# Sparse expert blocks started while tokens are still being routed

## The chip, the cores and the metric

The kernel runs on the 8 cores of one Trainium2 chip, all with the same program. Each core has two of the 16 sequences (4096 tokens of 1024 features) and all weights; the cores exchange nothing. The metric is the time of one execution on the device, in microseconds (us), of the slowest core.

## The reference

One layer, in float32. A running mean over time of the normalised, modulated input is added to the input; its normalised, modulated form `h` is routed to 2 of 8 experts per token, and what they give, weighted, is added.

```python
mod = (_silu(c) @ wmod).reshape(16, 6, 1, -1)
sa, ca, ga, sb, cb, gb = (mod[:, i] for i in range(6))
ga = (2 * (ga >= 0) - 1) * jnp.maximum(jnp.abs(ga), 0.25)   # gb likewise
h = _layernorm(x) * (1 + ca) + sa
x = x + ga * causal_mean(h)            # softmax over equal scores, lower triangle
h = _layernorm(x) * (1 + cb) + sb
probs = softmax(h @ gate_w.T)          # [tokens, 8]
w, sel = top_k(probs, 2)
x = x + gb * sum_e comb[:, e] * (h @ expert_w[e].T + expert_b[e])
```

Here x is [16, 2048, 1024], expert_w [8, 1024, 1024].

## The kernel before, in words

**Modulation.** TensorE forms the six modulation vectors for both sequences at once (`mod`, 16 steps of six products); they stay in SBUF.

**First stage.** The core's tokens are 32 tiles of 128 rows: 64 steps of time of one sequence and the same 64 of the other. A tile i goes through: load and statistics (`stats1`), scaling (`spread`), two products with the lower triangle into the two banks `acc`, which also hold the sum over all earlier tiles (`p_tri`), the eviction `evict` to `x1`, and two products with the rest of the triangle (`p_lo`). `x1` goes to `out` in HBM. Then statistics of `x1` (`stats2`), one square root for both tiles in work (`sqrt`, `root`), `norm` on ScalarE, `scale` on VectorE, `shift` on POOL: that is `h1`, stored to `h1s` in HBM. TensorE flips it (`flip`, 8 transposes of 128x128), ScalarE copies the result (`copies`), TensorE forms the `logits`, VectorE picks the two best (`pick`), a small product with a strict triangle (`rank`) gives each row its place in its expert's list, `place` turns that into row numbers, and `enlist` (POOL) writes token number and weight of both choices into the list `slots` in HBM by two indirect DMAs. The stages of up to three tiles are interleaved in turns of a loop over s; each engine runs its part of the turn in the order in which the program was written. Nothing is reordered at run time.

**Second stage.** After the last tile, `schedule` sorts the list's 128-row blocks by expert, padded to 71 in all (NB), and gives each its list rows (`rowsI`) and weight rows (`widx`). Even-numbered blocks walk through the first half of this order, odd ones through the second half, so that each of the two weight slots in SBUF (`wsl`, WA 2 MB and WB 2.5 MB a slot) changes its expert rarely; where the expert is the one already there, the index lies outside the table and the indirect DMA moves nothing. Per block j: `slots` reads 128 list entries, `gather` the rows of `h1s` (0.5 MB), `turn` flips them, `hcopies` copies, `block` forms 16 products of 128x512 into two of four banks (`ps0`, `ps1`, `ps4`, `ps5`), `base_rows` fetches the rows' present state from `out`, `finish` adds bias, multiplies by the gate row and adds the base, `put` scatters the rows back to `out`. Since two blocks may hold the same token, `base_rows(j)` waits until `put(j-1)` has landed. All six indirect DMAs of a block are issued by POOL, on one software queue. The first two weight slots (experts 0 and 4) are loaded ahead, at the end of the modulation.

**Names in the rows.** L187 and L193 are the products of `cum`, L204 `flip`, L215 `logits`, L223 `rest`, L231 `rank`, L241 `turn`, L261 `block`; L491 the add of the base rows in `finish`; L551 `copies`, L587 `hcopies`; on POOL L643 `base`, L649 `shift`, L656 `enlist`, L668 `slots`, L684 `gather`, L696 `base_rows`, L707 and L720 the two halves of the weights, L729 `put`.

## Time and profile before

| | |
|---|---|
| three runs | 1788.97 us (median), 1658.29 to 1799.27 |
| profiled execution | 1668.96 us; span of its slowest core (6) 1667.4, of the others 1639.7 to 1665.6 |
| busy, share of the span | TensorE 88%, VectorE 42%, POOL 41%, ScalarE 19% |
| chain that ended last | TensorE 72%, DMA 7%, issue 7%, POOL 6%, VectorE 5%, ScalarE 2% |
| DMA | 222.7 MB, mean 134 GB/s; POOL's software queue 134 MB, 25% of the 16 engines' span |

The page is one execution on its slowest core. Its shares are means over three stages that differ, so they say little by themselves; the rows below go by stage. A bracket behind a row of a timeline is the idle time of that engine before it, and what ended it.

### The profile page before, as it was taken

The page shows a single profiled execution, that of the slowest core. Times are in us where ns is not written, and L with a number is a line of the kernel's source. Part 1 is how long each engine was busy: PE and PEld are TensorE (multiplying, and loading weights), DVE is VectorE, ACT ScalarE, POOL GpSimd, SP SyncE. Part 2 cuts the span into 40 slices and gives each one's busy share as a digit, 9 for nine tenths or more (in the row PEclk, how much of TensorE's full clock was granted, in tenths as well). Part 3 has the DMA queues.
Part 4 walks back from the last instruction along what each step waited for, and adds up shares of the span by engine and source line. Part 5 has one row for each costly group of instructions (what it writes and reads, how often), then busy time and mean ns, then how long its engine had stood idle before and what let it go on. Part 6 is the DMA issues. An engine that isn't in the chain of part 4 may idle for free.

```text
span 1667.4 us, 14263 instructions; the slowest of 8 cores (1639.7 to 1667.4 us)
## 1 busy us (share of the span) xinstructions
PE 1465.2 (88%) x4120; PEld 723.8 (43%) x4120; DVE 708.3 (42%) x1416; ACT 323.3 (19%) x472; POOL 679.3 (41%) x558
## 2 busy tenths in 40 slices
PE   5895877777777549999999999999999999999996
PEld 2342444344444324444444444444444444444442
DVE  0105777877778523333332333332433232433332
ACT  0001333344434311111111111111111111111110
POOL 0002445555444334444434444434544434544441
PEclk9786677877777669999999999999999999999998
DMA  7679466755554113333264433355433355333334
GB/s 235 222 240 299 117 114 114 130 114 124 106 131 107 64 51 107 108 114 97 84 241 133 139 101 102 102 181 182 127 100 114 105 187 179 117 122 106 101 90 137
DMA packets 73149, 222.70 MB, mean 134 GB/s; under 512 B 31200, under 2 KB 31328, under 8 KB 68704
## 3 DMA queue, kind: packets, MB, share of 16 engines
q0 software_dynamic: 55440, 134.08, 25.1%
q1 hardware_dynamic: 15616, 65.17, 16.7%
q10 hardware_dynamic: 2016, 22.55, 4.0%
q8 instruction: 34, 0.56, 0.2%
q14 instruction: 43, 0.35, 0.1%
HBM read 462.72 MB, written 71.58 MB: 320 GB/s over the span
## 4 chain that ended last, share of the span: by engine, by line
PE 72%; DMA 7%; issue 7%; POOL 6%; DVE 5%; ACT 2%; ACTq 0%; DVEq 0%; POOLq 0%; SPq 0%
PE ps L261 55%; PE ps L215 6%; PE ps L178 5%; PE ps L241 4%; POOL h L649 4%; DMA wsl<-wmod 2%; DMA hG<-h1s,lt 2%; POOL slots L656 2%; PE ps L204 2%; PE ps L187 2%; ACT hT L551 2%; DMA xt<-x 1%; DMA out<-yb,lt 1%; DVE prod L393 1%; DVE st L333 1%
## 5 line engine op out<-in xcount | busy, mean ns | idle before, releaser
L261 PE MATMUL ps<-wsl,hT 128*128 128x512 f32 x2272 | 990.0, 594 | 3.0 <-DMA wsl<-WA,widx 1.9
L261 PEld LDWEIGHTS ps<-wsl,hT 128*128 128x128 f32 x2272 | 427.0, 191 | 515.1 <-issue 515.0
L482 DVE TENSOR_TENSOR yb<-ps,wsl 128x512 f32<-128x512 f32 x142 | 91.5, 686 | 579.3 <-PE ps L261 493.3
L587 ACT COPY hT<-ps 128x512 f32<-128x512 f32 x142 | 76.4, 589 | 838.8 <-PE ps L241 786.1
L696 POOL DMA_INDIRECT xr<-out,lt x71 | 74.4, 1048 | 349.5 <-DMA out<-yb,lt 349.2
L215 PE MATMUL ps<-gateT_s,hT 128*128 128x8 f32 x512 | 99.5, 332 | 63.3 <-ACT hT L551 56.2
L656 POOL DMA_INDIRECT slots<-vals,posI x64 | 69.5, 1085 | 208.2 <-DVE vals L402 198.0
L720 POOL DMA_INDIRECT wsl<-WB,widx x71 | 94.2, 1326 | 139.2 <-DVE yb L482 117.2
L643 POOL TENSOR_TENSOR xb<-xt,bbc 128x1024 f32<-128x1024 f32 x32 | 75.1, 2348 | 148.5 <-DMA xt<-x 121.5
L491 DVE TENSOR_TENSOR yb<-yb,xr 128x1024 f32<-128x1024 f32 x71 | 87.0, 1226 | 114.2 <-DMA xr<-out,lt 108.2
L178 PE MATMUL ps<-wsl,lhsC 128*128 128x512 f32 x192 | 105.8, 723 | 27.9 <-DMA vals<-vals 14.9
L215 PEld LDWEIGHTS ps<-gateT_s,hT 128*128 128x128 f32 x512 | 97.4, 292 | 70.2 <-issue 70.2
L187 PE MATMUL ps<-xm,triR 128*128 128x512 f32 x128 | 113.1, 1039 | 16.5 <-DVE xm L362 16.5
L241 PE MATMUL ps<-cst,hG 128*128 128x128 f32 x568 | 74.6, 275 | 25.8 <-DMA hG<-h1s,lt 25.7
L471 DVE SCALAR_TENSOR_TENSOR Gt<-gb,lt,t 128x1024 f32<-128x1024 f32 x71 | 90.9, 1280 | 11.6 <-issue 7.0
L241 PEld LDWEIGHTS ps<-cst,hG 128*128 128x128 f32 x568 | 66.9, 142 | 63.5 <-issue 63.5
L576 ACT ACTIVATE t<-gb,lt 128x1024 f32<-128x1024 f32 x71 | 82.2, 1158 | 61.2 <-DVE Gt L471 44.6
L488 DVE TENSOR_TENSOR yb<-yb,Gt 128x1024 f32<-128x1024 f32 x71 | 87.0, 1226 | 7.4
L684 POOL DMA_INDIRECT hG<-h1s,lt x71 | 77.6, 1093 | 27.1 <-issue 22.4
L729 POOL DMA_INDIRECT out<-yb,lt x71 | 72.9, 1026 | 33.1 <-issue 20.7
L668 POOL DMA_INDIRECT lt<-slots,rowsI x71 | 69.5, 979 | 36.2 <-issue 25.5
L542 ACT ACT_TABLE_LOAD x30 | 38.5, 1283 | 235.9 <-DVE mvs L336 235.9
(80 smaller groups left out, 965.6 us busy)
## 6 DMA issues: line engine op xcount, KB each, us to landing
wsl<-wmod ACTq DMA_DIRECT2D x11, 1536.0 KB, 8.4
xt<-x SPq DMA_DIRECT2D x32, 512.0 KB, 8.3
out<-x SPq DMA_DIRECT2D x32, 512.0 KB, 7.7
h1s<-h SPq DMA_DIRECT2D x32, 512.0 KB, 7.3
wsl<-wmod SPq DMA_DIRECT2D x5, 1536.0 KB, 8.1
wsl<-WB SPq DMA_DIRECT2D x1, 2560.0 KB, 30.6
wsl<-WB ACTq DMA_DIRECT2D x1, 2560.0 KB, 22.6
wsl<-WA SPq DMA_DIRECT2D x1, 2048.0 KB, 23.9
```

The lines of the kernel that those rows point to most:

```text
L178: ins = mm(ps[j6][:, :], lhsC[:, k * 128:(k + 1) * 128], wsl[:, r * 3072 + j6 * 512: r * 3072 + (j6 + 1) * 512], start=(k == 0), stop=(k = ...
L187: mm(acc[h][:, :], triR[:, s * 128:(s + 1) * 128], xm[:, s * D + h * 512: s * D + (h + 1) * 512], start=(i == 0), stop=True, skip_group_ch ...
L215: ins = mm(pL[:, 0:E], hT[:, s * D + k * 128: s * D + (k + 1) * 128], gateT[:, k * E:(k + 1) * E], start=(k == 0), stop=(k == KC - 1))
L241: ins = tr(pT[k // 4][:, (k % 4) * 128:(k % 4 + 1) * 128], hG[:, s * D + k * 128: s * D + (k + 1) * 128], idn)
L261: ins = mm(pY[s][og][:, :], hT[:, s * D + k * 128: s * D + (k + 1) * 128], wsl[:, s * WS + k * D + og * 512: s * WS + k * D + og * 512 + 512],
L471: stt(Gt[:, s * D:(s + 1) * D], gb1[:], ltf[:, (j % 4) * 4 + 2:(j % 4) * 4 + 3], t0[:], ALU.mult, ALU.add).then_inc(S["v_G"], 1)
L482: tt(yb[:, o:o + 512], pY[s][og][:, :], wsl[:, s * WS + 8 * D + og * 512: s * WS + 8 * D + og * 512 + 512], ALU.add).then_inc(sem, 1)
L488: tt(y, y, Gt[:, s * D:(s + 1) * D], ALU.mult).then_inc(sem, 1)
L491: tt(y, y, xr[:, s * D:(s + 1) * D], ALU.add).then_inc(sem, 1)
L576: eng.activation(t0[:], gb0[:], AF.Copy, scale=ltf[:, (j % 4) * 4 + 1:(j % 4) * 4 + 2]).then_inc(S["a_t0"], 1)
L656: eng.indirect_dma_start(out=lst[:, :], out_offset=IndirectOffsetOnAxis(posI[:, 2 * i + n:2 * i + n + 1], axis=0), in_=vals[:, i * 8 + 4 * ...
L720: eng.indirect_dma_start(out=wsl[:, s * WS + WA_N:(s + 1) * WS], out_offset=None, in_=wbh[:, :], in_offset=IndirectOffsetOnAxis(widx[:, j: ...
```

## The change

TensorE, VectorE, ScalarE and POOL get new orders. Let LEAD = 8, LAG = 11, NU = 25. From turn s = 11 on, each turn ("slot" u = s − 11) also works on the two blocks b = 2u and 2u + 1, in pieces between the pieces of the tile: 21 such slots while tiles last, then 4 without a tile. After tile u + 7 is placed, `choose(u)` takes, on VectorE, the expert with the most rows waiting (at least 256, since 8 + u tiles have listed 256 each and u pairs have taken 256 each), reserves its next 256 list rows for the two blocks, and sets the slot's weight index: nothing is moved where the expert is that of slot u − 2. Running counts (`pend`, `cE`) replace the accumulation in PSUM, with a product with all ones (`pC`) in place of `rest`. What still waits after 50 blocks is sorted by `schedule` as before, in 21 blocks. A weight load now serves a pair of blocks in the first part and one block each in the sorted rest. The two loads ahead of time go away, the blocks use the banks 5 to 7 in turn, their first half is evicted before the second half's products end (`p_m0`), `copies` follows `flip` in the same turn with one buffer, and there are eight `lt` buffers in place of four.

On TensorE `cum` is split into `before` (the two products with the triangle) and `after` (a wait for `evict`, then the two with the rest):

```diff
--- before.py
+++ after.py
         pe.wait_ge(S["d_const"], 16 * NCONST)
         mod()
-        cum(0)
-        for s in range(NT + 2):
-            if 1 <= s <= NT:
-                logits(s - 1)
-            if s >= 2:
-                rank(s - 2)
-            if s + 1 < NT:
-                cum(s + 1)
-            if s < NT:
-                flip(s)
-        rest(NT - 1)
-        turn(0)
-        for j in range(NB):
-            block(j)
+        before(0)
+        after(0)
+        for s in range(LAG + NU):
+            u = s - LAG
+            b = 2 * u
+            if u >= 0:
+                first_half(b)
+            if 1 <= s <= NT:
+                logits(s - 1)
+            if u >= 0:
+                turn(b + 1, min(s, NT))
+                second_half(b)
+            if 2 <= s < NT + 2:
+                rank(s - 2)
+            if s + 1 < NT:
+                before(s + 1)
+            if u >= 0:
+                first_half(b + 1)
+            if s + 1 < NT:
+                after(s + 1)
+            if s < NT:
+                flip(s, max(0, b + 2))
+            if u >= -1:
+                turn(b + 2, min(s + 1, NT))
+            if u >= 0:
+                second_half(b + 1)
+        for j in range(NF, NB):
+            first_half(j)
+            if j + 1 < NB:
+                turn(j + 1, NT)
+            second_half(j)
```

On VectorE, `choose` and the order of a turn:

```diff
+        def choose(u):
...
+            eng.max(m8[:], pend[:]).then_inc(sem, 1)
...
+            eng.max_index(mi[:], m8[:], pend[:]).then_inc(sem, 1)
...
+            stt(widx[:, u:u + 1], eq1[:], SKIP, tb1[:], ALU.mult, ALU.add).then_inc(sem, 1)
...
+            if u >= 1:
+                finish(b - 1)
+            if u >= 0:
+                gates(b)
             if s + 1 < NT:
                 stats1(s + 1)
             if 0 <= s < NT:
                 stats2(s)
...
             if s + 1 < NT:
                 spread(s + 1)
+            if u >= 0:
+                if s < NT:
+                    scale(s)
+                finish(b)
             if 2 <= s < NT + 2:
                 place(s - 2)
...
             if s + 1 < NT:
                 evict(s + 1)
+            if LAG - 2 <= s < LAG - 2 + NU:
+                choose(s - LAG + 2)
...
+            if u >= 0:
+                gates(b + 1)
```

On ScalarE, behind `sqrt`, `expo` and `norm` of the turn:

```diff
+            if u >= 0:
+                hcopies(b + 1)
+                gate0(b + 1)
+            if 0 <= s < NT:
+                copies(s)
+            if u >= -1:
+                hcopies(b + 2)
+                gate0(b + 2)
```

On POOL, a turn and then the sorted rest:

```diff
             if s + 2 < NT:
                 base(s + 2)
+            if u >= -1:
+                weights_a(u + 1)
+                gather(b + 2)
+                if u >= 1:
+                    put(b - 1)
+                weights_b(u + 1)
+                if u >= 0:
+                    base_rows(b)
+                gather(b + 3)
+            if u >= 0:
+                if s < NT:
+                    shift(s)
+                put(b)
+            if 2 <= s < NT + 2:
+                enlist(s - 2)
+            if u >= 0:
+                base_rows(b + 1)
+            if u >= -2:
+                slots(b + 4)
+                slots(b + 5)
...
+        for n in range(NF, NB):
+            if n > NF:
+                put(n - 1)
+                base_rows(n)
+            if n + 1 < NB:
+                weights_b(load(n) + 1)
+            if n + 2 < NB:
+                gather(n + 2)
+            if n + 4 < NB:
+                slots(n + 4)
+            if n + 2 < NB:
+                weights_a(load(n) + 2)
```

TensorE in one turn of the first stage, before:

```order
L215 MATMUL ps<-gateT_s,hT 128x8 x8
L223 MATMUL ps<-sel,rstB 128x8
L231 MATMUL ps<-sel,sutB 128x8
L187 MATMUL ps<-xm,triR 128x512 x2
L193 MATMUL ps<-xm,loR 128x512 x2
L204 MATMUL ps<-cst,h 128x128 x8
```

And in one merged slot, changed (L248 logits, L267 `turn`, L274 a block's products, L256 and L257 rank and counts, L214 and L223 the cumulative products, L236 `flip`):

```order
L274 MATMUL ps<-wsl,hT 128x512 x16
L248 MATMUL ps<-gateT_s,lhsC 128x8 x8
L267 MATMUL ps<-cst,hG 128x128 x8
L274 MATMUL ps<-wsl,hT 128x512 x8
L256 MATMUL ps<-sel,sutB 128x8
L257 MATMUL ps<-sel,onesB 128x8
L214 MATMUL ps<-xm,triR 128x512 x2
L274 MATMUL ps<-wsl,hT 128x512 x8
L223 MATMUL ps<-xm,loR 128x512 x2
L236 MATMUL ps<-cst,h 128x128 x8
L267 MATMUL ps<-cst,hG 128x128 x8
```

The 32 products of two blocks now stand in four pieces between the tile's own work (the first row holds the second half of one block and the first half of the next), and a `turn` stands directly behind `flip`.

POOL for one block of the second stage, before:

```order
L720 DMA wsl<-WB,widx 128x5120
L684 DMA hG<-h1s,lt 128x1024
L729 DMA out<-yb,lt 4096x1024
L696 DMA xr<-out,lt 128x1024
L668 DMA lt<-slots,rowsI 128x4
L707 DMA wsl<-WA,widx 128x4096
```

And in one merged slot, changed (L744 `base`, L750 `shift`, L757 `enlist`, L775 `slots`, L790 `gather`, L801 `base_rows`, L816 and L827 weights, L836 `put`):

```order
L744 TENSOR_TENSOR xb<-xt,bbc 128x1024
L816 DMA wsl<-WA,widx 128x4096
L790 DMA hG<-h1s,lt 128x1024
L836 DMA out<-yb,lt 4096x1024
L827 DMA wsl<-WB,widx 128x5120
L801 DMA xr<-out,lt 128x1024
L790 DMA hG<-h1s,lt 128x1024
L750 TENSOR_TENSOR h<-h,sbb 128x1024
L836 DMA out<-yb,lt 4096x1024
L757 DMA slots<-vals,posI 35456x4 x2
L801 DMA xr<-out,lt 128x1024
L775 DMA lt<-slots,rowsI 128x4 x2
```

Both puts, both base fetches and both weight halves now stand in one list with the tile's two additions, its two list writes and the next list reads.

## Rows read from the trace of the kernel before

**Rows 1.** Windows, core 6: stretch, length, busy us, PEclk, DMA share, GB/s.

```profile
0.00:146.00 146.00, 105.84 (x192) 43.97 (x192) 19.15 (x33) 6.09 (x8) 4.89 (x6) 0.80 0.76 252
...
299.00:606.70 307.70, 205.12 (x735) 124.56 (x736) 225.55 (x705) 114.19 (x174) 149.42 (x94) 0.73 0.48 106
606.70:1653.40 1046.70, 1040.35 (x2832) 490.08 (x2832) 345.39 (x350) 149.53 (x210) 450.66 (x416) 1.00 0.40 127
1653.40:1667.40 14.00, 0.00 (x0) 0.00 (x0) 3.74 (x4) 0.00 (x0) 1.01 (x1) 0.61 0.09 37
```

**Rows 2.** Timeline of TensorE, a turn: start, us, what, idle before.

```profile
445.20 3.56 PE L215 MATMUL ps<-gateT_s,hT 128*128 128x8 f32 x16 [1.99 <-ACT hT L551]
...
455.80 1.07 PE L204 MATMUL ps<-cst,h 128*128 128x128 f32 x8 [1.58 <-POOL h L649]
458.85 1.42 PE L215 MATMUL ps<-gateT_s,hT 128*128 128x8 f32 x6 [1.99 <-ACT hT L551]
```

**Rows 3.** Timeline of TensorE, turn 11 of the first stage.

```profile
299.06 1.92 PE L215 MATMUL ps<-gateT_s,hT 128*128 128x8 f32 x16 [2.30 <-ACT hT L551]
...
308.02 1.07 PE L204 MATMUL ps<-cst,h 128*128 128x128 f32 x8 [1.52 <-POOL h L649]
```

**Rows 4.** Timeline of TensorE, between the stages.

```profile
603.73 1.94 PE L241 MATMUL ps<-cst,hG 128*128 128x128 f32 x8 [21.45 <-DMA hG<-h1s,lt]
```

**Rows 5.** Timeline of all engines, an undisturbed block.

```profile
970.20 1.04 PE L241 MATMUL ps<-cst,hG 128*128 128x128 f32 x8
...
970.89 1.08 ACT L587 COPY hT<-ps 128x512 f32<-128x512 f32 x2 [12.49 <-PE ps L241]
...
971.07 13.90 PE L261 MATMUL ps<-wsl,hT 128*128 128x512 f32 x32
...
984.81 1.04 PE L241 MATMUL ps<-cst,hG 128*128 128x128 f32 x8
```

**Rows 6.** Timelines of POOL, TensorE and VectorE while both slots reload.

```profile
863.59 1.01 POOL L707 DMA_INDIRECT wsl<-WA,widx  x1 [0.30 <-issue]
...
866.64 0.99 POOL L684 DMA_INDIRECT hG<-h1s,lt  x1 [0.30 <-issue]
867.94 1.02 POOL L729 DMA_INDIRECT out<-yb,lt  x1 [0.30 <-issue]
883.79 1.01 POOL L696 DMA_INDIRECT xr<-out,lt  x1 [14.83 <-DMA out<-yb,lt]
...
882.51 1.07 PE L241 MATMUL ps<-cst,hG 128*128 128x128 f32 x8 [2.72 <-DMA hG<-h1s,lt]
...
888.40 1.23 DVE L491 TENSOR_TENSOR yb<-yb,xr 128x1024 f32<-128x1024 f32 x1 [13.01 <-DMA xr<-out,lt]
```

**Rows 7.** Timeline of POOL, an undisturbed block.

```profile
968.79 1.02 POOL L729 DMA_INDIRECT out<-yb,lt  x1 [0.31 <-issue]
973.93 1.01 POOL L696 DMA_INDIRECT xr<-out,lt  x1 [4.12 <-DMA out<-yb,lt]
```

**Rows 8.** The page's groups by line: count, busy us, mean ns, idle before.

```profile
L643 POOL TENSOR_TENSOR xb<-xt,bbc 128x1024 f32<-128x1024 f32 x32 | 75.1, 2348 | 148.5 <-DMA xt<-x 121.5
L491 DVE TENSOR_TENSOR yb<-yb,xr 128x1024 f32<-128x1024 f32 x71 | 87.0, 1226 | 114.2 <-DMA xr<-out,lt 108.2
```

**Rows 9.** Windows, core 6: modulation products, then two within reloads.

```profile
90.00:110.00 20.00, 20.00 (x39) 8.48 (x39) 0.00 (x0) 0.00 (x0) 0.00 (x0) 0.81 0.71 248
...
848.00:852.00 4.00, 4.00 (x17) 2.28 (x16) 0.69 (x1) 1.23 (x3) 1.38 (x2) 1.00 0.95 375
868.00:872.00 4.00, 4.00 (x11) 1.71 (x9) 0.00 (x0) 0.00 (x0) 0.96 (x1) 1.00 1.09 429
```

**Rows 10.** Timeline of TensorE on core 1, a late gather.

```profile
867.97 1.83 PE L241 MATMUL ps<-cst,hG 128*128 128x128 f32 x8 [1.98 <-DMA hG<-h1s,lt]
869.59 14.86 PE L261 MATMUL ps<-wsl,hT 128*128 128x512 f32 x32
```

396 lines of the change are left out of this document (216 added, 180 removed).

## The prediction

> **What bounds the kernel now.** I read the windows first: granted clock, busy time and DMA by stage [rows 1]. Up to 299 us come the modulation products and the first tiles; from 299 to 606.7 TensorE is busy 205 of 308 us at a granted clock of 0.73; from 606.7 to 1653.4 it is busy 1040 of 1047 us at 1.00. So the second stage is bound by TensorE and the first is not. The timeline of TensorE shows why: one turn lasts 458.85 − 445.20 = 13.65 us, its idle stretches end on POOL's `h` and on ScalarE's `hT`, and the logits take 3.56 us after such a gap [rows 2]. A turn in which the clock came back at once has them in 1.92 us, 128x128 flips in 1.07 [rows 3]. Between the stages TensorE idles 21.45 us, until the first gathered rows land [rows 4]. A block in the steady stage takes 984.81 − 970.20 = 14.61 us: 13.74 us of products (32 records, so 0.43 us for one of 512 columns at full clock) and 0.87 of flips; 71 blocks are 1037.3 us, so all stalls of that stage cost 1046.7 − 1037.3 = 9.4 us [rows 1, 5].
>
> The other resource to read is POOL's DMA queue where both weight slots are reloaded. POOL puts a block's rows out and fetches the next base rows only when they have landed. Undisturbed, from put to next base takes 973.93 − 968.79 = 5.1 us [rows 7]; with WA and WB ahead in the queue it takes 883.79 − 867.94 = 15.9 us, VectorE waits 13 us for `xr`, and TensorE lost 2.72 us to a late gather [rows 6].
>
> **The change, part by part.** The sum stands against the profiled execution: span 1667.4, 1.6 us outside it, 1668.96 in all. The median of the three runs shown is 1788.97, 7% above; the lowest is 1658.29.
>
> *Up to the first block.* Logits of turn 10 begin at 299.06 [rows 3]; there the first merged slot begins (slot 11). The eleven turns ahead keep their work. `copies` now follows `flip` in the same turn, so the logits start some 1.3 us sooner, while the square root behind it comes 1 us later on ScalarE; I take nothing, ±0.5 us a turn. The seeding of the pipe adds 11 tiny VectorE instructions and six DMA issues of about 1.3 us on POOL ahead of `shift`: +8 us.
>
> *A merged slot on TensorE*, at full clock: two blocks 29.22; eight records of cumulative products 8 × 0.43 = 3.44; flips 0.87; logits 1.92; two ranks 0.2. That is 35.7 us. `turn(b+2)` stands right behind `flip` and writes the banks that ScalarE must copy first; a copy pair ends 971.97, 0.73 us after the last flip [rows 5], so with the semaphores 1 us is lost: 36.7. 21 slots hold a tile and two blocks.
>
> *A merged slot on POOL's queue.* By the seeded inputs the most-waiting expert is never that of two slots ago: all 25 slots reload all their weights, 2.1 + 2.6 MB; before there were 7 reloads behind the two first loads. In the reload [rows 6], 5.8 MB (WA, WB, gather, put) landed 20.2 us after WA's issue; less 2.5 us for issue and landing that is 0.326 MB/us. The chain in a slot: WA, gather, put of b−1 (3.15 MB) land after 1.0 + 9.7 + 1.5 = 12.2 us; WB and base rows of b (3.15 MB) 9.7 us later; VectorE's add 1.3 [rows 8]; put(b) to base(b+1) 5.1; then on POOL base, two `slots`, `xb` 2.35 [rows 8] and the next WA: 6.5. Sum 34.8. The tile's own traffic (x in, two tiles out, 1.57 MB) runs on the same engines: some 1 MB of it inside the loaded parts, +3.1. The chain needs 37.9 us, TensorE 36.7: **I take 38.0 a slot**, 21 × 38 = 798. On VectorE, `finish(b)` stands ahead of `evict(s+1)`, for which TensorE waits in `after`; by my laying out xr lands at 19 to 22 us of the slot, the evictions end at 23 to 26, TensorE arrives at 25.5. That is where a late queue stalls it. VectorE itself is covered: 225.55 us for 22 tiles is 10 us, twice 345.39/71 = 4.9 for the blocks, 2 for `choose`: 22 of 38 us [rows 1]. Bounds: 36.7 if the queue hides, and with the 0.24 MB/us (248 GB/s) of the modulation loads [rows 9] both loaded parts take 13.1 instead of 9.7: 45.
>
> *Four slots without a tile* (s = 32 to 35): TensorE 29.2 each and 2 for the last logits, 119; the chain without `xb` and tile traffic 32.3: 127 taken.
>
> *The tail*: 21 sorted blocks, 306.8 us. It reloads 8 or 9 times (seeded inputs), about every 2.4 blocks, where now it is once in ten. The three pairs of reloads in the trace leave stalls of 9.4 us at most, 3 a pair [rows 1]. In the tail `weights_b` is issued behind `put` and `base_rows`, that is some 10 us after the block before ends (before: as soon as its banks are read), for products due at 21.5; WB needs 8 us, and a gather of the next block rides behind it, due at the same time. A lone reload should cost 1 to 2 us, a second one straight behind it 7 to 8: +25 (bounds 9 and 60).
>
> *The end*: 14 us as now [rows 1].
>
> Sum: 299 + 8 + 798 + 127 + 307 + 25 + 14 = 1578, with 1.6 outside the span **1580 us**, 89 us or 5.3% below the profiled 1669. What leaves: 21 turns and the seam, 307.7, against 21 × (38 − 29.2) = 185.
>
> The clock. In the merged stage TensorE is to be busy over 95%, and the stage that is busy like that has 1.00 [rows 1]. The Trainium skill (TensorE: Matmul & The Clock Gate, The HAM clock gate) says a peak-current limit takes a die to 13/16 once three of its cores run dense matmuls. This trace shows 0.81 on this core in the modulation products [rows 9] and 1.00 in a thousand microseconds of dense blocks, so in this execution the measurement speaks against the rule for the stage in question.
>
> The HBM page of the skill (HBM Reference, Specifications) gives a core 358 GB/s when both of a pair stream. The trace had 375 and 429 GB/s in four-microsecond windows of a reload [rows 9]; at 358 the loaded parts would take 8.8 us, by which the chain would hide behind TensorE and the sum would be 1551. The end-to-end 0.326 of this kernel's own reload, with descriptors and gathers in it, is nearer to the case and decides.
>
> **Rivals.**
> A. *Everything hides.* The queue's traffic slips under the products (no stall at all in the page's steady stretches speaks for it), 36.7 a slot and 29.7 for the four, tail +9: 299 + 4 + 771 + 119 + 307 + 9 + 14 = 1523, 1525 us. Chance 0.17.
> B. *The clock drops in every slot.* Where core 1 waited 1.98 us for a gather, its next flips took 1.83 us in place of 1.04 and the block 14.86 in place of 13.90: 1.7 us [rows 10]. In the first stage idle stretches of 2 us leave the logits at the low level each turn [rows 2]. If each merged slot has such a stretch, by the copy before `turn(b+2)` or by the late eviction, it pays 2 to 5 us more: 25 × 3.5 = 88, 1667 us, no difference. Against it: the planned gap is 1 us, and the core of the page came out of 2.72 us with flips of 1.07 [rows 6]. Chance 0.15, a third of it below 1635.
> C. *The queue becomes the bound: slower.* Eight cores now load weights all the time, and put, base rows and weights share one queue. At 0.24 MB/us a slot needs 45 us and the four 39: 21 × 7 + 4 × 7 = 175, 40 more for the tail: 1795. It is slower than before from (1669 − 1580)/25 = 3.6 us a slot over my 38, that is from about 0.26 MB/us. For it: 249 GB/s are wanted all through ((4.7 + 3.1 + 1.6) MB in 38 us), as much as the modulation stage moved at a DMA share of 0.76 [rows 1]. Against it: that stage did not wait for its queue. Chance 0.13.
> D. *The limit at 0.81 does come.* 21 × 36.7 + 119 + 307 = 1197 us of TensorE at 13/16: +276, about 1850. It would meet the kernel before as well. The page named above is its ground; the two long runs of before show that something can cost 7%, and 1580 × 1.072 is 1694. Chance 0.06.
> E. *It does not do what it says*: choice or list comes late, blocks wait for their rows and nothing overlaps but the seam: 1669 − 21 for the seam, and 24 reloads more at up to the 1.5 us of a reload in a pair now, about 1670. Chance 0.04; `slots` are issued two slots ahead of use.
>
> **How the numbers follow.** My forecast (36.7 to 41 us a slot, tail +9 to +45: 1540 to 1635) has 0.45, A 0.17, B 0.15, C 0.13, D 0.06, E 0.04. The range runs from 1520 (A whole) to 1700 (B, E, the near half of C, and the forecast at the long runs' 7%): what is left out is the far half of C and most of D. About 2%, 33 us, is what a measurement of this kernel can tell from no change: faster is the forecast, A and a third of B, 0.67, with part of the rest if the kernel before is measured near its median, 0.72; same 0.14, slower 0.14.
>
> **What would show it.** Right: slots of 37 to 39 us between logits of successive tiles; clock 1.0 from 300 us on; the wait of `xr` (base rows) on `out` near 10 us once a slot and 4 once; POOL's DMA 4.7 MB richer in each slot; no seam; a tail of about 330 us with waits on `wsl` or `hG` at reloads. Wrong: `ps<-xm,loR` waiting for `x` by many microseconds in each slot (rival C), clock below 0.95 in the merged stage (B, D), or gathers waiting for `lt`.

## The result: 0.6% slower, and the profile after

Over 20 runs of each, side by side, the changed kernel takes 1671.99 us (median; lowest 1662.05) and the kernel before 1657.74 (lowest 1654.47). In some executions of any kernel here the cores of one die are granted a lower clock than the others and take longer; "undisturbed" means without these, and a column for cores 4 to 7 stands where cores 0 to 3 were so in nearly all executions. The ratio of the undisturbed runs is 1.0063, 95% interval 1.0038 to 1.0089: slower, but within the 2% that the prediction takes as no change. The forecast of 1580 us, faster, missed the sign, though the measured time lies in its range. The profiled execution took 1662.05 us; its slowest core is core 1, with a span of 1660.4 us, and that one is read below.

The windows of core 1 (columns as in [rows 1]): up to 146 us as there, though the modulation ends sooner here, then by the changed kernel's own stages: the 21 slots with a tile, the rest with four slots without one and 21 sorted blocks, and the end.

```profile
0.00:146.00 146.00, 101.88 (x210) 43.06 (x211) 29.51 (x55) 7.63 (x10) 10.63 (x9) 0.89 0.66 209
283.15:1165.70 882.55, 798.02 (x2387) 405.93 (x2388) 458.21 (x1165) 204.11 (x295) 370.06 (x294) 0.94 0.70 225
1165.70:1647.30 481.60, 440.48 (x1173) 208.03 (x1171) 159.94 (x251) 61.38 (x88) 172.01 (x161) 0.96 0.53 179
1647.30:1660.40 13.10, 0.10 (x1) 0.00 (x0) 3.14 (x3) 0.00 (x0) 1.01 (x1) 0.59 0.01 3
```

The overlap happens: TensorE is busy 798 of 882.55 us where tile and blocks share a slot. But neither its occupation (90%) nor its granted clock (0.94) is that of the steady stage before (1040 of 1047 us at 1.00, [rows 1]). A slot takes 882.55/21 = 42.0 us, not 38. Through the same view, what TensorE waited for in those 21 slots (engine, tile, line, releaser: us in total, times, longest):

```profile
PE ps L248 <- DVE nmx L427: 43.2, 19, 4.1
PE ps L223 <- DVE x L478: 23.0, 5, 14.3
PE ps L267 <- ACT lhsC L655: 18.3, 21, 0.9
```

The third is the copy that the forecast had at 1 us a slot. The second is the late eviction, 14.3 us of it in the first slot. The first, the largest, comes in nearly every slot and was not in the forecast at all: `logits(s-1)` (L248) waits for `pick(s-2)` (L424 to L436), which must have read the one PSUM tile `pL` before it is written again. VectorE's timeline around one such wait shows what `pick` stands behind: `finish(b-1)`, `gates(b)` and the statistics of two tiles.

```profile
509.71 0.69 DVE L569 TENSOR_TENSOR yb<-ps,wsl 128x512 f32<-128x512 f32 x1 [2.74 <-PE ps L274]
510.50 3.27 DVE L575 TENSOR_TENSOR yb<-yb,Gt 128x1024 f32<-128x1024 f32 x1
513.88 1.22 DVE L578 TENSOR_TENSOR yb<-yb,xr 128x1024 f32<-128x1024 f32 x1
515.02 1.28 DVE L557 SCALAR_TENSOR_TENSOR Gt<-gb,lt,t 128x1024 f32<-128x1024 f32 x1
...
519.22 0.15 DVE L424 MAX8 v<-ps 128x8 f32<-128x8 f32 x1
...
519.63 0.13 DVE L427 TENSOR_SCALAR nmx<-v 128x1 f32<-128x1 f32 x1
```

The second eviction of the block before starts at 509.71, as soon as TensorE has made its result; `nmx` is there 10 us later. In between TensorE has one half block of 7 us to do. So it runs dry, and its timeline and windows (in the second fence, of the same stretch) show that it pays twice, once idle and once in the clock:

```profile
519.96 3.56 PE L248 MATMUL ps<-gateT_s,lhsC 128*128 128x8 f32 x16 [3.49 <-DVE nmx L427]
523.37 1.95 PE L267 MATMUL ps<-cst,hG 128*128 128x128 f32 x8
525.11 7.86 PE L274 MATMUL ps<-wsl,hT 128*128 128x512 f32 x16
...
534.66 7.03 PE L274 MATMUL ps<-wsl,hT 128*128 128x512 f32 x16
```

```profile
519.90:523.40 3.50, 3.44 (x17) 3.47 (x17) 2.49 (x8) 3.46 (x6) 0.00 (x0) 0.50 0.89 250
523.40:525.10 1.70, 1.70 (x9) 1.70 (x10) 1.20 (x2) 0.95 (x2) 0.00 (x0) 0.50 0.91 354
525.10:532.80 7.70, 7.70 (x18) 3.25 (x17) 0.73 (x2) 1.68 (x3) 2.71 (x3) 0.89 0.99 391
```

After 3.49 us of idling the granted clock is 0.50, TensorE's lower level of 1.2 GHz: logits 3.56 us where 1.92 do at the upper, flips 1.95 for 1.07, half a block 7.86 for 7.03. Over the 21 slots, in windows of 2 us, the sum of 2 × (1 − granted clock) is 53 us.

The queue, in POOL's timeline of the same slot, and the one VectorE row that ends its wait for base rows:

```profile
508.12 0.98 POOL L775 DMA_INDIRECT lt<-slots,rowsI  x1 [5.59 <-DMA slots<-vals,posI]
...
510.33 2.35 POOL L744 TENSOR_TENSOR xb<-xt,bbc 128x1024 f32<-128x1024 f32 x1
512.84 1.84 POOL L816 DMA_INDIRECT wsl<-WA,widx  x1 [0.16 <-issue]
...
516.25 1.02 POOL L836 DMA_INDIRECT out<-yb,lt  x1 [0.27 <-issue]
517.54 1.01 POOL L827 DMA_INDIRECT wsl<-WB,widx  x1 [0.27 <-issue]
529.80 1.00 POOL L801 DMA_INDIRECT xr<-out,lt  x1 [11.25 <-DMA out<-yb,lt]
...
541.72 1.02 POOL L836 DMA_INDIRECT out<-yb,lt  x1 [7.27 <-DVE yb L578]
...
546.03 1.40 POOL L801 DMA_INDIRECT xr<-out,lt  x1 [0.81 <-issue]
```

```profile
539.67 1.22 DVE L578 TENSOR_TENSOR yb<-yb,xr 128x1024 f32<-128x1024 f32 x1 [4.13 <-DMA xr<-out,lt]
```

From WA's issue until `put` has landed pass 529.80 − 512.84 = 17.0 us (forecast 12.2), until the base rows are there another 9.9 (9.7), from `put(b)` to `base_rows(b+1)` 4.3 (5.1). This slot is a slow one; over 20 slots of core 1 the means are 15.5 us from WA's issue to the landed put, 10.4 from there to `put(b)` (forecast 9.7 + 1.3), 4.9 to `base_rows(b+1)` and 10.4 to the next WA (6.5), 41.2 in all. What comes on top in the last part is in the first row: before it reads the next list entries, POOL waits for the landing of `enlist`, small packets in the same queue: 113 us in 23 waits over the whole kernel, the longest, 18.1, ahead of and in the first slot:

```profile
294.73 1.00 POOL L775 DMA_INDIRECT lt<-slots,rowsI  x1 [18.14 <-DMA slots<-vals,posI]
```

The queue moved 256.7 MB in the profile's table, against 134 before.

Behind the merged stage TensorE waited as follows (same columns as above):

```profile
PE ps L267 <- DMA hG<-h1s,lt: 29.3, 6, 9.4
PE ps L274 <- DVE yb L569: 9.9, 1, 9.9
PE ps L274 <- DMA wsl<-WA,widx: 1.9, 1, 1.9
```

29 blocks of 14.61 us and the logits are 425.5 of 481.6 us, so 56 are lost: 41 in these waits, and some 15 that are left over, which I put down to the clock (0.96 over the stretch). The front took less than the forecast's account has: the first merged slot begins at 283.15, not 307.

### The profile page after: what moved, and what is told of

It reads as the page before. It is cut to its first block, busy times and chain, and to the rows that moved or that the text cites. A ratio compares the mean times of both kernels' runs of the same rounds, so it can differ in the third digit from the quotient of the medians.

```text
span 1660.4 us, 14762 instructions; the slowest of 8 cores (1634.5 to 1660.4 us)
## 1 busy us (share of the span) xinstructions
PE 1434.5 (86%) x4120; PEld 710.5 (43%) x4120; DVE 755.3 (45%) x1809; ACT 326.1 (20%) x472; POOL 625.7 (38%) x508
## 4 chain that ended last, share of the span: by engine, by line
PE 51%; DMA 19%; DVE 13%; issue 11%; ACT 2%; POOL 2%; DVEq 0%; ACTq 0%; POOLq 0%
PE ps L274 35%; DMA out<-yb,lt 7%; PE ps L205 4%; DMA xr<-out,lt 4%; PE ps L267 4%; PE ps L214 4%; DMA hG<-h1s,lt 3%; DMA slots<-vals,posI 3%; PE ps L248 2%; DMA wsl<-wmod 2%; DVE yb L575 2%; DVE st L388 2%; DVE st L389 2%; PE ps L223 2%; DVE Gt L557 1%
## 5 line engine op out<-in xcount | busy, mean ns | idle before, releaser
L274 PE MATMUL ps<-wsl,hT 128*128 128x512 f32 x2272 | 1024.0, 608 | 12.7 <-DVE yb L569 9.9
L274 PEld LDWEIGHTS ps<-wsl,hT 128*128 128x128 f32 x2272 | 439.8, 197 | 542.4 <-issue 542.4
L801 POOL DMA_INDIRECT xr<-out,lt x71 | 79.4, 1118 | 361.8 <-DMA out<-yb,lt 314.6
L836 POOL DMA_INDIRECT out<-yb,lt x71 | 79.6, 1121 | 276.7 <-DVE yb L578 268.6
L578 DVE TENSOR_TENSOR yb<-yb,xr 128x1024 f32<-128x1024 f32 x71 | 87.0, 1225 | 103.3 <-DMA xr<-out,lt 98.3
L267 PE MATMUL ps<-cst,hG 128*128 128x128 f32 x568 | 89.9, 311 | 50.0 <-DMA hG<-h1s,lt 31.7
L744 POOL TENSOR_TENSOR xb<-xt,bbc 128x1024 f32<-128x1024 f32 x32 | 75.7, 2365 | 131.5 <-DMA xt<-x 106.9
L248 PE MATMUL ps<-gateT_s,lhsC 128*128 128x8 f32 x512 | 75.5, 284 | 56.7 <-DVE nmx L427 48.2
L655 ACT COPY lhsC<-ps 128x512 f32<-128x512 f32 x64 | 34.5, 589 | 455.3 <-PE ps L236 400.3
L775 POOL DMA_INDIRECT lt<-slots,rowsI x71 | 69.7, 982 | 139.4 <-DMA slots<-vals,posI 113.3
L205 PE MATMUL ps<-wsl,lhsC 128*128 128x512 f32 x192 | 90.1, 632 | 27.1 <-DMA vals<-vals 15.7
L575 DVE TENSOR_TENSOR yb<-yb,Gt 128x1024 f32<-128x1024 f32 x71 | 108.7, 1531 | 7.4
L214 PE MATMUL ps<-xm,triR 128*128 128x512 f32 x128 | 83.0, 783 | 32.9 <-DVE xm L417 32.9
L267 PEld LDWEIGHTS ps<-cst,hG 128*128 128x128 f32 x568 | 77.4, 166 | 70.7 <-issue 70.7
L248 PEld LDWEIGHTS ps<-gateT_s,lhsC 128*128 128x128 f32 x512 | 73.8, 229 | 75.7 <-issue 75.7
L223 PE MATMUL ps<-xm,loR 128*128 128x512 f32 x128 | 70.1, 668 | 23.7 <-DVE x L478 23.0
L757 POOL DMA_INDIRECT slots<-vals,posI x64 | 66.5, 1040 | 60.1 <-DVE vals L460 44.9
```

Of the source, the lines that this page charges most:

```text
L205: ins = mm(ps[j6][:, :], lhsC[:, k * 128:(k + 1) * 128], wsl[:, r * 3072 + j6 * 512: r * 3072 + (j6 + 1) * 512], start=(k == 0), stop=(k = ...
L214: mm(acc[h][:, :], triR[:, s * 128:(s + 1) * 128], xm[:, s * D + h * 512: s * D + (h + 1) * 512], start=(i == 0), stop=True, skip_group_ch ...
L223: ins = mm(acc[h][:, :], loR[:, s * 128:(s + 1) * 128], xm[:, s * D + h * 512: s * D + (h + 1) * 512], start=False, stop=True, skip_group_ ...
L248: ins = mm(pL, hTs[:, k * 128:(k + 1) * 128], gateT[:, k * E:(k + 1) * E], start=(k == 0), stop=(k == KC - 1))
L267: ins = tr(pT[k // 4][:, (k % 4) * 128:(k % 4 + 1) * 128], hG[:, s * D + k * 128: s * D + (k + 1) * 128], idn)
L274: return mm(bank(j, og)[:, :], hT[:, s * D + k * 128: s * D + (k + 1) * 128], wsl[:, w * WS + k * D + og * 512: w * WS + k * D + og * 512 ...
```

## Experiments

The two candidates for the 42 us are `pick`'s place on VectorE and the weights' bytes in POOL's queue (4.7 MB a slot). Kernels of one group ran on the same chip, beside the kernel before. "Mean slot" is the time between the logits of successive tiles in the profile, the first slot left out, as are those without a tile; unless a core is named, it is the mean of the eight cores, with their range. In the changed kernel it is 40.9 us (40.1 to 41.7; core 1 has 41.7), and in the same kernel on the second chip 41.4 (41.0 to 41.8). A difference of less than 1 us between two kernels is therefore no more than cores and chips differ by.

### First chip: each suspect alone (before: 1678.41 us)

The changed kernel itself did not run on this chip. The median span of undisturbed cores was 1652 us in the kernel before, 1631 in e1, 1602 in e2, 1627 in e3 and 1640 in e6; in the changed kernel, on the chip of the result, it was 1651, on the second chip 1668. So how much each gains over the changed kernel is known only to some 17 us; the waits and the slots are read instead.

**e1: `pick(s-2)` ahead of `finish(b-1)`.**

```diff
+            if u >= 0 and s < NT + 2:
+                pick(s - 2)
             if u >= 1:
                 finish(b - 1)
...
-            if 2 <= s < NT + 2:
+            if 2 <= s and u < 0:
                 pick(s - 2)
```

> Only VectorE's order changes: in a merged slot pick(s-2) stands first, ahead of finish(b-1), gates(b) and both statistics. Theory 1 (the wait of the logits on the pick ahead of them, and the low clock behind it, are what the forecast left out): the 48 us of that wait go, and most of the 47 us by which TensorE's busy time in the merged stage is over 21 x 35.7 us; the slots fall from 42 to 38 or 39 us, the kernel gets 65 to 95 us faster than the changed one, to about 1590. Theory 2 (POOL's queue with put, weights and base rows sets the slot, TensorE would only wait elsewhere): the slots stay at 40 us or more, under 25 us gained, and the waits turn up at the products of the rest triangle, for the eviction.

Measured: 1670.9 us (undisturbed 1653.53 and 1654.71, against 1674.19 and 1678.41 of the kernel before). On core 1 the wait for `pick` is gone, and another stands in its place:

```profile
PE ps L223 <- DVE x L478: 58.9, 15, 14.5
```

Mean slot 40.5 us (39.5 to 42.1), on core 1 40.1, there mostly in pairs of some 37 and 42 to 48. Theory 1 had the cause of the wait for `pick` right, not its worth; the mark of theory 2, late evictions and 40 us a slot, is what came. The eviction stands on VectorE behind `finish(b)`, which waits for base rows; first VectorE and then TensorE in one of the long slots:

```profile
806.69 1.23 DVE L578 TENSOR_TENSOR yb<-yb,xr 128x1024 f32<-128x1024 f32 x1 [12.05 <-DMA xr<-out,lt]
```

```profile
809.89 3.75 PE L223 MATMUL ps<-xm,loR 128*128 128x512 f32 x4 [8.67 <-DVE x L478]
```

**e2: no weights are loaded from the third to the 25th slot** (those blocks use the wrong expert's weights; the row numbers, lists and all other transfers stay).

```diff
-            tt(eq1[:], ev[:, 2 + u:3 + u], ev[:, u:u + 1], ALU.is_equal).then_inc(sem, 1)
+            w = u if u < 2 else 2 + u
+            tt(eq1[:], ev[:, 2 + u:3 + u], ev[:, w:w + 1], ALU.is_equal).then_inc(sem, 1)
```

> Leaves out part of the computation: from the third merged slot on no weights are loaded in the first 25 slots, the blocks use what lies in the two weight slots. 4.7 MB a slot leave POOL's queue, every wait and every other instruction stays. Theory 1: the wait of the logits on the pick stays at its least, 1.45 us, and the clock goes on falling in part of the slots; 40 us a slot, 20 to 50 us faster than the changed kernel. Theory 2: the slots fall to the 37 us of TensorE, 90 us or more faster.

Measured: 1635.68 us (undisturbed 1614.56 and 1624.25). Mean slot 39.2 (39.0 to 39.4). With the bytes gone the eviction is late once only, in the first slot (10.7 us on core 1), and the wait for `pick` remains, 28.7 us in 19 slots, as theory 1 had it. Two slots in TensorE's timeline:

```profile
770.25 1.92 PE L248 MATMUL ps<-gateT_s,lhsC 128*128 128x8 f32 x16 [1.45 <-DVE nmx L427]
772.03 1.07 PE L267 MATMUL ps<-cst,hG 128*128 128x128 f32 x8
772.93 7.03 PE L274 MATMUL ps<-wsl,hT 128*128 128x512 f32 x16
...
808.77 1.92 PE L248 MATMUL ps<-gateT_s,lhsC 128*128 128x8 f32 x16 [1.82 <-DVE nmx L427]
810.55 1.23 PE L267 MATMUL ps<-cst,hG 128*128 128x128 f32 x8
811.57 8.61 PE L274 MATMUL ps<-wsl,hT 128*128 128x512 f32 x16
```

The least wait is 1.45 us, and in the slot shown costs no more than that; behind 1.82 us another 1.7 are lost in the flips and the half block.

**e3: put, and the base rows, ahead of the weights in POOL's queue.**

```diff
-                weights_a(u + 1)
                 gather(b + 2)
                 if u >= 1:
                     put(b - 1)
-                weights_b(u + 1)
+                weights_a(u + 1)
                 if u >= 0:
                     base_rows(b)
+                weights_b(u + 1)
```

> Only POOL's order changes in the merged slots: gather(b+2), put(b-1), weights_a, base_rows(b), weights_b, gather(b+3). The put lands without 2.1 MB ahead of it and the base rows are fetched ahead of 2.6 MB. Theory 1: the waits of VectorE for xr and of TensorE for the late eviction go (9 us of the 23 stand outside the first slot) and with them the slots of 45 us and more, in which VectorE starts late and picks late; 20 to 45 us faster, the least wait of 1.45 us stays in each slot. Theory 2: 70 us or more faster, as the chain of put and base rows is some 10 us a slot shorter.

Measured: 1731.31 us (1688.24 to 1773.47). The undisturbed cores took 1627 us, as in e1 and 25 below the kernel before, so the edit does not make the kernel slower, as its median alone would say. On core 1 TensorE's wait for the eviction fell to 3.6 us in the whole stage, that for `pick` was still 27.7 us in 17, and the mean slot was 40.7 (40.2 to 41.0). The order alone brings the slots nowhere near 36.7, as theory 2 would have it.

**e6: three products of 512 columns into a free bank ahead of the logits' wait**, so that TensorE is not idle there (their results are not used).

```diff
...
+                for _ in range(3):
+                    mm(ps[5 + (2 * b + 2) % 3][:, :], tri, cst[:, 0:512],
+                       start=True, stop=True, skip_group_check=True)
```

> Adds work: ahead of the wait of the logits, TensorE forms three products of 128x512 that nobody reads (2.6 us at full clock) into a bank that is free, in 21 slots. Part one of theory 1, the wait itself (1.45 to 4 us), is filled and not taken away; part two, the clock: if the gap is what lets the clock fall, logits, flips and products behind it run at full clock, 1.5 to 3 us a slot back, less up to 1.1 us where the wait was shorter than the filling: 10 to 45 us faster than the changed kernel although work was added. If the clock falls for another reason: 25 us slower or no difference.

Measured: 1678.22 us (lowest 1657.08), mean slot 41.0 (40.5 to 41.6; core 1 40.5). On core 1 the granted clock of 290 to 1140 us is 0.98 where the changed kernel has 0.94, and the wait for `pick` falls from 43.2 to 4.2 us; but 3 × 0.43 = 1.3 us of products a slot go in for it (the expectation has 2.6, which is wrong), and late evictions still cost 21.3 us. So filling the gap does hold the clock, and gains next to nothing in the slots.

### Second chip: both at once (before: 1659.98 us, 17 runs)

The changed kernel again, the yardstick of this chip:

> The changed kernel itself, unedited, on the same chip as the three that follow, so that they are compared with it and not over chips. Every theory: within 1% of the kernel before, on the slow side.

It took 1688.66 us, 1.0163 of before (1.0115 to 1.0210), so it is slower than the kernel before here too, and by more than expected. The median span of undisturbed cores on this chip was 1650 us in the kernel before, 1668 in the changed kernel, 1550 in e8, 1662 in e9 and 1642 in e7.

**e8: e1 and e2 together** (output as in e2).

> Leaves out part of the computation: no weights are loaded from the third merged slot to the 25th. Pick first in VectorE's slot as well. Theory now: two bounds of nearly the same height stand in a merged slot, the logits' wait for the pick with the low clock behind it (39.1 us a slot alone, in the run without reloads) and the queue (40.4 alone, in the run with pick first). With both away the slots fall to TensorE's 36.7 us and the gain is more than the sum of the two alone: 21 x 5 = 100 us or more below the changed kernel. If the two were independent costs: 25 + 45 = 70 us.

Measured: 1577.01 us (undisturbed 1559.81 to 1561.31), 0.9415 of before (0.9395 to 0.9435). Every slot behind the first takes 36.5 us, on all eight cores. Window and waits of core 1, merged stage:

```profile
283.00:1100.00 817.00, 782.95 (x2492) 395.79 (x2491) 449.39 (x1210) 206.54 (x305) 382.40 (x307) 0.99 0.43 132
```

```profile
PE ps L267 <- ACT lhsC L658: 17.4, 20, 0.9
PE ps L223 <- DVE x L478: 15.5, 1, 15.5
```

So the forecast's slot of 36.7 us on TensorE is right, and the two causes make a square: mean slot 40.9 to 41.4 with both, 40.5 without the first, 39.2 without the second, 36.5 without either. Each hides part of the other: taken away alone they give up to 1 us and some 2, together 4.5 to 5. Where the other is already gone, `pick` is worth 2.7 us and the loads 4.0. The forecast expected about this ratio (0.947) of the whole kernel; it is reached only by one that leaves the loads out.

**e9: e1 and e3 together; e7: also the tail's order in the queue and the place of `turn`, the two edits shown below with e13.**

> Pick first on VectorE, and put(b-1) ahead of weights_a, base_rows(b) ahead of weights_b on POOL; all work is done. By the theory of two bounds this shortens the queue's chain by the 4.7 MB that stand ahead of put and base rows, and takes the other bound away: 37 to 38.5 us a slot, 70 to 100 us below the changed kernel. If the queue binds by its bytes and not by the order in it (9.4 MB a slot), the order gains nothing: 40 us a slot, 25 us below.

> As before, with two more: the sorted rest takes the order of the kernel before on POOL (weights_b and gather ahead of put and base_rows), and turn(b+2) stands between the halves of second_half(b+1) and not behind flip, so that ScalarE copies under products. The waits of TensorE for hG in the rest (31 us in six) should fall to 10, the 21 waits of 0.87 us for the copies to nothing: 30 to 45 us below the one before it, some 110 to 140 below the changed kernel, and faster than the kernel before by 5% or more.

Measured: 1689.2 us, 1.0161 (1.0133 to 1.0189), and 1666.51, 1.002 (0.9982 to 1.0057). Mean slots 41.1 (40.6 to 42.2) and 41.1 (40.6 to 41.8). Both missed what was expected of them by far: e9 takes what the changed kernel takes, so not even the 25 us of its second theory came, and e7 lies 22 us below it, not 110 to 140. With `put` and the base rows ahead of the weights the eviction is as late as before: on core 4 of e9 18 times, 60.1 us, in e1 on core 1 58.9. In e7 on core 2, behind the merged stage, TensorE's waits for `hG` fall to 13.6 us (31.9 in the changed kernel beside it), and waits of 15.0 for WA and 17.4 for `finish` stand there in their place (5.1 and 11.4).

### Third and fourth: fewer bytes in a kernel that computes everything

If the bytes bind (e2 and e8, against e3 and e9, speak for it), they must be avoided. The choice already skips a load where the expert is that of two slots ago; with "most rows waiting" this never happens. **e10 and e11** take `pick` first, let that expert be taken again as long as 256 of its rows wait, and start at 10 or 12 tiles so that this happens often (by the count in the expectations some 8 of 23 and 11 of 21 loads). **e12** is the control: `pick` first and 12 tiles, but the old choice.

```diff
-LEAD = 8
+LEAD = 12
...
+            ts(keep[:], pend[:], 255.5, 8192.0, ALU.is_ge, ALU.mult).then_inc(sem, 1)
+            stt(score[:], i8c, ev[:, u:u + 1], keep[:], ALU.is_equal, ALU.mult).then_inc(sem, 1)
+            tt(score[:], score[:], pend[:], ALU.add).then_inc(sem, 1)
-            eng.max(m8[:], pend[:]).then_inc(sem, 1)
+            eng.max(m8[:], score[:]).then_inc(sem, 1)
...
```

**e13** is e11 with the tail's queue in the order of the kernel before, and `turn(b+2)` in the middle of the second block's second half: behind the four products that end its first bank and ahead of the four of the other (the expectations call this "between the two weight halves"; all eight products use WB):

```diff
-        def second_half(j):
+        def second_half(j, between=None):
...
             ins.then_inc(S["p_m0"], 1)
+            if between:
+                between()
             for k in range(4, KC):
...
-            if u >= -1:
+            if u == -1:
                 turn(b + 2, min(s + 1, NT))
             if u >= 0:
-                second_half(b + 1)
+                second_half(b + 1, lambda: turn(b + 2, min(s + 1, NT)))
...
         for n in range(NF, NB):
-            if n > NF:
-                put(n - 1)
-                base_rows(n)
             if n + 1 < NB:
                 weights_b(load(n) + 1)
             if n + 2 < NB:
                 gather(n + 2)
+            if n > NF:
+                put(n - 1)
+                base_rows(n)
```

> pick(s-2) first on VectorE in a merged slot; the slots begin once 10 tiles are routed; and the choice takes the expert whose weights lie in the buffer of two slots ago as long as 256 of its rows wait, else the one with most (a count by random routing gives some 8 of 23 loads that then bring nothing). Theory, the weights' bytes are what holds a slot once pick is out of the way: the slots behind a skipped load take 36.5 us, the others 40 to 44, mean near 39 against 40.4; with two slots fewer merged the time is 1610 to 1640, 0.97 to 0.985 of before. Rival, the length of a slot is set by the many small software-queue transfers and not by the weights: mean 40.4 as without the rule, 1660. Rival, slower: the rule drains the two experts in the buffers, the waits move to the loads that are left, which then come in bursts: 1680.

> As the run with 10 tiles, with the slots begun once 12 are routed: some 11 of 21 loads bring nothing. Theory of the bytes: mean of the 17 merged slots 37.5 to 38.5, 1590 to 1625, the best so far that computes everything. Small-transfer rival: 40.4 a slot, about 1650. Later start costs nothing by itself in either, as a turn is 12.7 us and a pair 24.2 whether they lie together or apart, against 36.5 a merged slot without waits.

> The control: pick first and the slots begun once 12 tiles are routed, with the choice of the changed kernel (most waiting rows), so that nearly every load brings 4.7 MB. Both theories: slots as with pick first alone, 40.4, four of them fewer, 4 x 4 us less than pick first alone: about 1650, 0.99 to 1.0 of before. The difference to the run that keeps the expert at 12 tiles is what the bytes cost in a kernel that computes everything: 30 us or more by the theory of the bytes, under 5 by the rival.

> As keeping the expert with 12 tiles, and behind the first stage the queue's order of the kernel before (weights and gathers ahead of put and base_rows), and TensorE's turn between the two weight halves of the second block in a slot instead of ahead of both. Theory: the tail of the changed kernel lost 56 us to late gathers, weights and blends where the undisturbed block of before lost almost none; the order gives back 10 to 25 us of it: 1575 to 1610. Rival, those waits come from the put itself and from sorting, whatever the order: within 5 us of the run without it.

| | us, median | of before (1710.15) | mean slot, cores 4 to 7 | cores 4 to 7, median span (before: 1650.0) |
|---|---|---|---|---|
| e12, later start | 1705.85 | 0.997 | 40.4 | 1640.1 |
| e10, keep, 10 tiles | 1652.37 | 0.966 | 38.6 | 1598.1 |
| e11, keep, 12 tiles | 1654.43 | 0.967 | 37.5 | 1599.0 |
| e13, keep, tail, turn | 1603.35 | 0.938 | 37.5 | 1555.9 |

The last column is the one to go by: the times of one kernel differ by up to 116 us on this chip (e12: 1668.95 to 1784.82), these spans by 19 at most (one execution of the kernel before, with 1870.3, is left out). By it the bytes are worth 41 us (e12 against e11), the theory's side of its 30, with 237.84 and 190.66 MB in POOL's queue, ten loads of 4.7 MB fewer. The windows of core 5 from 380 to 1000 us, e12 and then e11:

```profile
380.00:1000.00 620.00, 567.78 (x1747) 283.20 (x1746) 336.54 (x856) 147.28 (x215) 269.42 (x215) 0.96 0.71 231
```

```profile
380.00:1000.00 620.00, 595.30 (x1870) 300.42 (x1869) 356.94 (x966) 156.83 (x231) 288.31 (x231) 0.98 0.59 185
```

The 231 GB/s that were moved become 185, and TensorE is 27.5 us busier in the same stretch. In microseconds e10 and e11 are 12 and 29 above the upper ends expected, on a chip on which the kernel before is 3% above its time elsewhere; as a ratio e10 lies just below the range. e13 lies in its range.

The last four, on a fourth chip (before: 1724.99), take e13 apart: **e14** is without the turn's edit, **e15** without the tail's order, **e16** without `pick` first, **e17** is e13 again.

> Pick first, keeping the expert, 12 tiles, and in the part behind the first stage POOL's order of the kernel before; the turn stays ahead of both halves. Theory, the tail's loss is order: gathers stood behind put and base_rows, so TensorE waits for hG 9 us at a time; 20 to 30 us under the same kernel with the new order, merged slots still 36.5 at least. Rival, the tail's loss is the copies' delay behind a whole block, mended by the turn's place: within 5 us of it.

> Pick first, keeping the expert, 12 tiles, and the turn of block b+2 between the two weight halves of block b+1; the tail's order is the changed kernel's. Theory: the 17 merged slots take 35.4 instead of 36.5 us, since the copies of the turned rows run beside the second half: 17 x 1.1 = 19 us, and the hG waits of some 39 us in the tail stay. Rival as above: the hG waits go with it.

> All but pick first: VectorE keeps the changed kernel's order, finish(b-1), gates and sums ahead of pick(s-2). Theory: TensorE's logits again wait for pick in every slot, some 2 us each and part of it paid in the granted clock behind the gap: 17 x 2 to 2.5 = 35 to 45 us over the kernel with all four. Rival, that wait only took up slack that the weights left: under 15 us.

> The kernel with all four (pick first, keep the expert at 12 tiles, tail order, turn between the halves) once more beside the three that lack one part, for the comparison on one chip and for its ratio against before: 0.93 to 0.965; near 1560 us where no die is slower than the other.

| | us, median | of before | cores 4 to 7, median span (before: 1675.1) | mean slot, cores 4 to 7 |
|---|---|---|---|---|
| e17, all | 1612.40 | 0.935 | 1576.2 | 37.8 |
| e15, not the tail's order | 1626.29 | 0.943 | 1597.4 | 37.2 |
| e14, not the turn | 1637.31 | 0.949 | 1583.8 | 38.1 |
| e16, not `pick` first | 1640.49 | 0.951 | 1612.7 | 40.2 |

By the medians the tail's order, the turn and `pick` are worth 14, 25 and 28 us, by cores 4 to 7 21, 8 and 36 (without one execution of e14 with 1765.9 and one of e15 with 1699.3). The first and the last are clear. The turn's is not: executions of one kernel differ by as much (e17 1599.56 to 1623.45, e14 1616.35 and up), and the mean slot hardly moves. Its own mark is in the quick slots, which take 35.4 us with it and 36.5 without; the 17 × 1.1 = 19 us expected of that do not show in the mean, and on the third chip e11 and e13 have the same 37.5. The tail's order shows in TensorE's waits behind the merged stage, on core 6 of e15 and then of e14:

```profile
PE ps L269 <- DMA hG<-h1s,lt: 22.5, 5, 9.4
```

```profile
PE ps L269 <- DMA hG<-h1s,lt: 9.3, 2, 8.2
```

The rival for e14 (the copies, not the order) falls with these rows. e16's rival (that `pick` only took up slack) falls with its 28 to 36 us, about the 35 to 45 expected; the wait for `pick` itself is 30.0 us in 14 slots on core 6.

e13 and e17 beat both kernels: 0.938 and 0.935 of before on their chips, 0.943 and 0.941 by cores 4 to 7, and their lowest (1596.98, 1599.56) are 3.5 and 3.3% below the lowest of before on any chip here (1654.47).

## Why the prediction was wrong, step by step

| term | forecast | after, core 1 |
|---|---|---|
| up to the first merged slot | 299 + 8 | 283.15 |
| 21 slots with a tile | 798 | 882.55 |
| four slots, 21 blocks | 127 + 307 + 25 | 481.6 |
| the end | 14 | 13.1 |
| sum | 1578 | 1660.4 |

**The step that failed first** is that "VectorE itself is covered", with 22 of 38 us. It is true as a sum, 458.21/21 = 21.8 us, and says nothing of when. Of VectorE's order the forecast laid out one place, `finish(b)` ahead of `evict(s+1)`. The other, `finish(b-1)`, `gates` and the sums ahead of `pick(s-2)`, on which the logits depend through one PSUM tile, it passed over: "The clock drops in every slot" was rival B, priced at 3.5 us a slot, but placed at the copy and the late eviction. Its price, 1667 us, is 5 us from what was measured, by a wait that neither it nor the forecast names; that is luck. What was needed could be had beforehand: the order of the changed kernel, and durations from the page of the kernel before, two of whose groups are

```profile
L482 DVE TENSOR_TENSOR yb<-ps,wsl 128x512 f32<-128x512 f32 x142 | 91.5, 686 | 579.3 <-PE ps L261 493.3
L471 DVE SCALAR_TENSOR_TENSOR Gt<-gb,lt,t 128x1024 f32<-128x1024 f32 x71 | 90.9, 1280 | 11.6 <-issue 7.0
```

The second half's eviction takes 0.7 us, product and add 1.2 each, the gate row 1.3, the statistics of two tiles 3.1 and `pick` up to `nmx` 0.5: 8 us, for which TensorE has half a block of 7. With `pick` first the wait is gone (e1); with the loads gone and `pick` left in its place it is 28.7 us, and a slot takes 2.7 us more than without either.

**The second, and by e8 the larger,** is the chain of the queue, 37.9 us. On core 1 it measures 41.2: the first put lands after 15.5 us on average, not 12.2, which is about the 3.1 that the forecast had added for the tile's traffic, and from the last base rows to the next WA pass 10.4, not 6.5. Missing there was the wait of `slots` for `enlist` (18.1 us at the first slot, 4.3 on average in the other 22). With `pick` out of the way a slot takes 40.5 us: the mechanism of rival C, well short of its 45. The price of 0.326 MB/us came from one reload with little beside it. The windows above show the DMA engines full (share 0.91 and 0.99, 354 and 391 GB/s) where tile, weights and rows coincide, beside a mean of 225. So it is, as I read it, not the rate alone that binds, but one landing waited for behind another. That `slots` waits for `enlist` was not taken away by itself; its share in the 40.5 is read, not tested. The Trainium skill (HBM Reference, Specifications) states 358 GB/s a core where both of a pair stream, by which the forecast would have had the chain hidden. The two windows lie at the figure and 9% above it, and the chain does not hide.

**The tail** was mis-sized: 25 us of stalls and 8 for the four slots forecast, 56 measured. The mechanism was named right for the gathers, and e14 and e15 show it; WB was not waited for. Of the 56, 41 are waits, of which the longest takes 9.9 us, for `finish`, where the forecast had 8 for the worst, and some 15 are left for products at less than the full clock (0.96 over that stretch), for which it had nothing.

**The first slot** took 55.7 us against the forecast's 38, which is 18 of the 84.5 us that the 21 slots took too long. It took 49 to 58 on the cores of e8 as well, so neither cause above makes it: the first list entries stand behind the first slot's 4.7 MB of weights (the row with 18.14 us above). That is read from the rows, not tested.

**Right**: TensorE's slot (36.7 against 36.5), the end, the vanished seam. **Too high**: the front, by 24 us. Of these, 16.5 are modulation and first statistics, which end at 129.6 us on core 1 here and at 146.2 on core 6 of the kernel before. Its other cores lie between 129.5 and 149.1, so as far as these rows go that is a difference of cores and not of the change. With `copies` behind `flip` in the same turn, turns take 12.7 us instead of 13.65 (taken as nothing, ± 0.5), which gives 8; the seeding took back 9, as forecast (8).

Of the signs that were to show it wrong, the clock below 0.95 came (0.94), and a small wait of `loR` for `x`; a list entry came late, though to `slots` and not to the gathers.

**Rival D**, the limit at 0.81: in core 1's merged stage it is granted, or nearly (0.78 to 0.84), in 4 of the 347 windows of 2 us in which TensorE is busy throughout. Not the cause; but see below.

## What to carry to other kernels

When two stages are merged in written order, cost each engine's list as a sequence with deadlines, not as a busy share: for every single-buffered hand-over, add up what stands ahead of its release on the releasing engine. Two causes that cover one another each look small when tested alone (here 1.3 and 3.4% below the kernel before) and give 6% together, so test the pair. Bytes in a shared software queue are better not moved than sorted: choosing work that reuses what is loaded gave 41 us, another order of the queue in the slots none.

## What the runs showed of the hardware

**What a short wait costs in the clock.** After 1.45 us idle TensorE kept 2.4 GHz; after 1.82 us a half block took 8.61 us instead of 7.03, after 3.49 us the logits came at 0.50 from their first product (rows above). It is no fixed price: before, 2.72 us cost nothing in the flips behind them [rows 6].

**0.81 under traffic.** Cores 0 to 3 of the third chip were granted 0.81 in dense products without any idle time, in bursts. Windows of e13's core 0:

```profile
960.00:963.00 3.00, 3.00 (x8) 1.33 (x7) 0.09 (x1) 1.14 (x2) 2.39 (x3) 1.00 0.36 61
...
966.00:969.00 3.00, 3.00 (x7) 1.33 (x6) 2.86 (x5) 0.00 (x0) 1.62 (x2) 0.81 0.98 382
969.00:972.00 3.00, 3.00 (x15) 1.95 (x13) 0.38 (x2) 2.92 (x4) 0.68 (x1) 0.81 0.89 314
...
981.00:984.00 3.00, 3.00 (x10) 1.23 (x10) 1.92 (x2) 0.00 (x0) 0.00 (x0) 1.00 0.97 380
984.00:987.00 3.00, 3.00 (x9) 1.33 (x8) 0.73 (x1) 0.00 (x0) 0.00 (x0) 1.00 0.24 96
```

Of its 298 fully busy windows of 2 us between 390 and 1000 us, 52 are at 0.81 or near (0.78 to 0.84), with a mean of 258 GB/s, and 226 at 1.00 with 159. In e12, with more weights, core 0 has 86 of 284 (280 GB/s against 190). The kernel before has none in 511 on core 6. The tie is loose: the row at 981 has 380 GB/s at 1.00, and 12 of the 52 have less than 100 GB/s. The Trainium skill (TensorE: Matmul & The Clock Gate, The HAM clock gate) puts 13/16 down to a current limit under dense products on three cores of a die; these rows agree with the level, but in the profiled execution of the kernel before a thousand microseconds of dense products did not bring it. That traffic has a part in it is a coincidence in rows, not tested; the other cores of the die may have one as well.

**VectorE beside POOL.** The product of two SBUF tiles at L575 took 3.27 us at 510.50, with POOL's addition at 510.33, and 1.53 us on average over 71. The Trainium skill (SBUF — State Buffer, SBUF: two separate sides) says that a VectorE instruction with two SBUF inputs waits for the whole of a GpSimd instruction that reads SBUF and began before it; the row agrees: POOL is done at 512.68, L575 at 513.77, 1.1 us later, which is near the 1.22 of the like addition at L578 alone.
